# Routing of a finished batch: four attention pairs instead of three, and one VectorE operation per step

**Profile.** The page is one execution under the profiler, slowest core; times in us unless marked ns, Lnnn a source line. Parts: engine busy times, 40 slices in busy tenths (PEclk is TensorE's granted clock), DMA queues, the critical chain, the costliest instruction groups (busy, mean ns, idle before and its releaser), DMA issues. The chain is left out here.

```text
span 2260.7 us, 47341 instructions
## 1 busy us (share of the span) xinstructions
PE 2160.3 (96%) x13613; PEld 1934.9 (86%) x13613; DVE 1635.7 (72%) x4579; ACT 1277.5 (57%) x2771; POOL 856.0 (38%) x1030
## 2 busy tenths in 40 slices
PE   7999999999999999999999999999999999869996
PEld 6899999988888999898888998888899998659985
DVE  5777777778777777777777777787777776655557
ACT  4555555555645555556555556556555555526654
POOL 3333333324326333234245333343363332354454
PEclk9999999999999999999999999999999999789998
DMA  3001000010001100100002000100010000233453
GB/s 102 19 19 37 19 19 19 19 34 20 20 15 40 57 19 19 34 25 20 12 23 72 19 19 19 38 16 20 20 58 19 19 14 5 73 99 123 123 185 105
DMA packets 96532, 92.43 MB, mean 41 GB/s; under 512 B 7528, under 2 KB 87928, under 8 KB 96344
## 3 DMA queue, kind: packets, MB, share of 16 engines
q1 hardware_dynamic: 89864, 72.40, 10.8%
q0 software_dynamic: 6480, 17.77, 2.1%
HBM read 66.07 MB, written 24.07 MB: 40 GB/s over the span
## 5 line engine op out<-in xcount | busy, mean ns | idle before, releaser
L1033 POOL TENSOR_SCALAR probs<-probs,inverse 128x128 f32<-128x128 f32 (+7 forms) x512 | 381.9, 748 | 793.7 <-DVE inverse L957 793.1
L874 ACT ACTIVATE probs<-banks,shift 128x128 f32<-128x128 f32 (+7 forms) x512 | 379.2, 741 | 266.9 <-DVE shift L951 262.5
L880 ACT ACTIVATE probsT_high<-turnP 128x512 fp32r<-128x512 f32 (+2 forms) x640 | 322.8, 531 | 180.9 <-PE turnP L808 173.7
L961 DVE TENSOR_TENSOR probsT_low<-turnP,probsT_high 128x512 fp32r<-128x512 f32 (+2 forms) x640 | 375.4, 604 | 21.1 <-ACT probsT_high L880 15.5
L808 PE MATMUL turnP<-ident,probs 128*128 128x128 f32 x2304 | 339.3, 272 | 0.3 <-issue 0.3
L948 DVE TENSOR_REDUCE row_max<-banks 128x1 f32<-128x128 f32 (+6 forms) x448 | 307.4, 686 | 0.0
L808 PEld LDWEIGHTS turnP<-ident,probs 128*128 128x128 f32 x2304 | 276.0, 140 | 31.0 <-issue 0.5
L727 PE MATMUL unitP<-probsT_high,v_low 128*128 128x512 f32 (+2 forms) x640 | 252.7, 395 | 12.0 <-DVE probsT_low L961 11.4
L798 PE MATMUL banks<-kT_high,qT_high 128*128 128x512 f32 (+2 forms) x768 | 235.6, 361 | 11.1 <-DVE qT_low L927 3.8
L727 PE MATMUL unitP<-probsT_low,v_high 128*128 128x512 f32 (+2 forms) x640 | 230.5, 360 | 0.0
L727 PE MATMUL unitP<-probsT_high,v_high 128*128 128x512 f32 (+2 forms) x640 | 230.1, 360 | 0.0
(11 more groups left out here) (263 smaller groups left out, 5240.2 us busy)
## 6 DMA issues: line engine op xcount, KB each, us to landing
x_stage<-x_disp SPq DMA_DIRECT2D x71, 129.0 KB
raw_wqk<-in_L_attn_w_q SPq DMA_DIRECT2D x66, 128.0 KB, 2.2
raw_wqk<-in_L_attn_w_k SPq DMA_DIRECT2D x66, 128.0 KB, 2.3
raw_wv<-in_L_attn_w_v SPq DMA_DIRECT2D x33, 256.0 KB, 2.9
raw_wo<-in_L_attn_w_o SPq DMA_DIRECT2D x32, 256.0 KB, 2.6
w_routed<-y_rows SPq DMA_DIRECT2D x8, 1024.0 KB, 13.7
x_stage<-in_L_attn_query SPq DMA_DIRECT2D x4, 1024.0 KB, 5.5
stream<-in_L_attn_query SPq DMA_DIRECT2D x4, 1024.0 KB, 5.6
```

The source lines that it names most:

```text
L874: act.activation(probs[quad][:, i, 0:keys], slot[:, at0:at0 + keys], ACT.Exp, bias=shift[:, row:row + 1], scale=SCALE, accum_out=row_sum[: ...
L880: act.activation(high, source, ACT.Copy).then_inc(turn_high, 1)
L961: dve.tensor_tensor(low, source, high.bitcast(F32), ALU.subtract).then_inc(turn_low_done, 1)
L1033: pool.tensor_scalar(r, r, inverse[:, row:row + 1], 1.0, ALU.mult, ALU.mult).then_inc(divided, 1)
```

**Timings so far.**

| | before |
|---|---|
| time, median of three runs | 2262.32 us |
| time of the profiled execution | 2262.44 us |
| its span in the profile | 2260.7 us |
| granted TensorE clock, mean | 0.984 |
| TensorE (PE) busy | 2160.3 us, 96% |
| TensorE weight loads (PEld) | 1934.9 us, 86% |
| VectorE (DVE) busy | 1635.7 us, 72% |
| ScalarE (ACT) busy | 1277.5 us, 57% |
| GpSimd (POOL) busy | 856.0 us, 38% |

**Computes.**

```python
out = attn @ w_o + b_o                       # attn: 16 heads of softmax(mask(q k^T)) v
x = layernorm(query + out)
scores = softmax(x @ W_router, axis=-1)      # 8 experts
topk_vals, topk_idx = top_k(scores, 2)
combine = einsum('bsk,bske->bse', topk_vals, one_hot(topk_idx, 8))
h = silu(einsum('td,edh->eth', xf, We_gate)) * einsum('td,edh->eth', xf, We_up)
y_all = einsum('eth,ehd->etd', h, We_down)
routed = einsum('etd,te->td', y_all, combine)
shared = silu(x @ Ws_gate) * (x @ Ws_up) @ Ws_down
out = layernorm(x + routed + shared)
```

**Change tried.** The routing of a batch now takes four pairs. The first is as before. The second keeps the turns and the logits. The shift before the softmax, the softmax and the picks move to the third, the shift as two parts and the picks as 15, each of one VectorE operation, four steps apart. Ranks, slots and the sending of the rows move to the fourth, the slots as six parts three steps apart. The wait on the semaphore that links two such operations stands ahead of the second one instead of right behind the first. The loops that ran over the other pairs start one pair later. After the attention, the routing of the last batch issues the same operations in the same order.

```diff
-VECTOR_LAG = {"stats": 0, "moments": 0, "row": 3.0, "logit": 2.0, "shift": 0, "pick": 0, "rank": 2.0, "slots": 0, "x": 0, "q": 3.0, "k": 3.0, "v": 3.0, "o": 2.0, "score": 1.0, "inverse": 5.0, "turn": 2.5, "unit_end": 1.5}
+VECTOR_LAG = {"stats": 0, "moments": 0, "row": 3.0, "logit": 2.0, "shift": 0, "pick": 0, "rank": 2.0, "place": 0, "x": 0, "q": 3.0, "k": 3.0, "v": 3.0, "o": 2.0, "score": 1.0, "inverse": 5.0, "turn": 2.5, "unit_end": 1.5}
...
-        insert(46.5, dict(kind="shift"))
-        insert(49.5, dict(kind="softmax"))
-        for part in range(4):
-            insert(53.5 + 5 * part, dict(kind="pick", part=part))
     if route == 3:
+        for part in range(2):
+            insert(2.5 + 5 * part, dict(kind="shift", part=part))
+        insert(11.5, dict(kind="softmax"))
+        for part in range(15):
+            insert(16.5 + 4 * part, dict(kind="pick", part=part))
+    if route == 4:
         insert(6.5, dict(kind="rank", bank=1, banks=1, frees=("a_placed", 1)))
-        insert(12.5, dict(kind="slots"))
+        for part in range(6):
+            insert(10.5 + 3 * part, dict(kind="place", part=part))
...
-    def shift_scores(self, dve, b):
-        self.wait(dve, "a_read", b, 2)
-        self.link(dve, b, 8, dve.reduce_max(self.best[:], self.score[:], AX.X))
-        dve.tensor_tensor(self.score[:], self.score[:], self.over_experts(self.best), ALU.subtract).then_inc(self.sems["a_exp_in"], 1)
+    def shift_scores(self, dve, b, part):
+        if part == 0:
+            self.wait(dve, "a_read", b, 2)
+            dve.reduce_max(self.best[:], self.score[:], AX.X).then_inc(self.sems["a_link"], 1)
+        else:
+            self.wait(dve, "a_link", b, 8)
+            dve.tensor_tensor(self.score[:], self.score[:], self.over_experts(self.best), ALU.subtract).then_inc(self.sems["a_exp_in"], 1)
 
     def exps(self, act, b):
         self.wait(act, "a_exp_in", b, 1)
         act.activation(self.score[:], self.score[:], ACT.Exp).then_inc(self.sems["a_exp_out"], 1)
 
-    def first_of_equal(self, dve, b, k, dst, values, top):
-        order = self.order[:].unsqueeze(1).to_broadcast([P, self.NB, self.E])
-        self.link(dve, b, k, dve.tensor_tensor(dst[:], values[:], self.over_experts(top), ALU.is_equal))
-        self.link(dve, b, k + 1, dve.tensor_tensor(dst[:], dst[:], order, ALU.mult))
-        self.link(dve, b, k + 2, dve.reduce_max(self.best[:], dst[:], AX.X))
-        self.link(dve, b, k + 3, dve.tensor_tensor(dst[:], dst[:], self.over_experts(self.best), ALU.is_equal))
+    def first_of_equal(self, dve, b, part, dst, values, top):
+
+        if part == 0:
+            return dve.tensor_tensor(dst[:], values[:], self.over_experts(top), ALU.is_equal)
+        if part == 1:
+            order = self.order[:].unsqueeze(1).to_broadcast([P, self.NB, self.E])
+            return dve.tensor_tensor(dst[:], dst[:], order, ALU.mult)
+        if part == 2:
+            return dve.reduce_max(self.best[:], dst[:], AX.X)
+        return dve.tensor_tensor(dst[:], dst[:], self.over_experts(self.best), ALU.is_equal)
 
     def pick_part(self, dve, b, part):
-        score, first, rest, pick = self.score, self.first_hot, self.rest, self.pick
+
+        score, first, rest, pick, linked = self.score, self.first_hot, self.rest, self.pick, self.sems["a_link"]
         if part == 0:
             self.wait(dve, "a_exp_out", b, 1)
-            self.link(dve, b, 9, dve.reduce_sum(self.total[:], score[:], AX.X))
-            self.link(dve, b, 10, dve.reciprocal(self.total[:], self.total[:]))
-            self.link(dve, b, 11, dve.tensor_tensor(score[:], score[:], self.over_experts(self.total), ALU.mult))
-        elif part == 1:
-            self.link(dve, b, 12, dve.reduce_max(self.top1[:], score[:], AX.X))
-            self.first_of_equal(dve, b, 13, first, score, self.top1)
+            dve.reduce_sum(self.total[:], score[:], AX.X).then_inc(linked, 1)
+            return
+        self.wait(dve, "a_link", b, 8 + part)
+        if part == 1:
+            dve.reciprocal(self.total[:], self.total[:]).then_inc(linked, 1)
         elif part == 2:
-            self.link(dve, b, 17, dve.scalar_tensor_tensor(rest[:], first[:], -4.0, score[:], ALU.mult, ALU.add))
-            self.link(dve, b, 18, dve.reduce_max(self.top2[:], rest[:], AX.X))
+            dve.tensor_tensor(score[:], score[:], self.over_experts(self.total), ALU.mult).then_inc(linked, 1)
         elif part == 3:
-            self.first_of_equal(dve, b, 19, pick, rest, self.top2)
+            dve.reduce_max(self.top1[:], score[:], AX.X).then_inc(linked, 1)
+        elif part < 8:
+            self.first_of_equal(dve, b, part - 4, first, score, self.top1).then_inc(linked, 1)
+        elif part == 8:
+            dve.scalar_tensor_tensor(rest[:], first[:], -4.0, score[:], ALU.mult, ALU.add).then_inc(linked, 1)
+        elif part == 9:
+            dve.reduce_max(self.top2[:], rest[:], AX.X).then_inc(linked, 1)
+        elif part < 14:
+            self.first_of_equal(dve, b, part - 10, pick, rest, self.top2).then_inc(linked, 1)
+        else:
             dve.tensor_tensor(self.hot[:, 0:self.NB, :], pick[:], first[:], ALU.add).then_inc(self.sems["a_hot"], 1)
...
-        self.wait(dve, "a_placed", b, 1)
-        self.link(dve, b, 23, dve.tensor_copy(self.run[:], self.posn[:, NB, :]))
-        self.link(dve, b, 24, dve.tensor_tensor(self.prod[:], self.first_hot[:], self.posn[:, 0:NB, :], ALU.mult))
-
-    def place_slots(self, dve, b):
-        self.link(dve, b, 25, dve.reduce_sum(self.slot[:, 0, :], self.prod[:], AX.X))
-        self.link(dve, b, 26, dve.tensor_tensor(self.prod[:], self.pick[:], self.posn[:, 0:self.NB, :], ALU.mult))
-        self.link(dve, b, 27, dve.reduce_sum(self.slot[:, 1, :], self.prod[:], AX.X))
-        dve.tensor_copy(self.slot_index[:], self.slot[:]).then_inc(self.sems["a_slots"], 1)
+
+    def place_part(self, dve, b, part):
+
+        linked = self.sems["a_link"]
+        if part == 0:
+            self.wait(dve, "a_placed", b, 1)
+            dve.tensor_copy(self.run[:], self.posn[:, self.NB, :]).then_inc(linked, 1)
+            return
+        self.wait(dve, "a_link", b, 22 + part)
+        if part == 1:
+            dve.tensor_tensor(self.prod[:], self.first_hot[:], self.posn[:, 0:self.NB, :], ALU.mult).then_inc(linked, 1)
+        elif part == 2:
+            dve.reduce_sum(self.slot[:, 0, :], self.prod[:], AX.X).then_inc(linked, 1)
+        elif part == 3:
+            dve.tensor_tensor(self.prod[:], self.pick[:], self.posn[:, 0:self.NB, :], ALU.mult).then_inc(linked, 1)
+        elif part == 4:
+            dve.reduce_sum(self.slot[:, 1, :], self.prod[:], AX.X).then_inc(linked, 1)
+        else:
+            dve.tensor_copy(self.slot_index[:], self.slot[:]).then_inc(self.sems["a_slots"], 1)
...
-    ROUTE_STEPS = [attention_schedule(route=k)[0] for k in (1, 2, 3)]
+    ROUTE_STEPS = [attention_schedule(route=k)[0] for k in (1, 2, 3, 4)]
...
-                        if part == 3:
+                        if part == ROUTES:
                             send_half(route, 0, 0)
...
-                        for part in (1, 2, 3):
+                        for part in range(1, ROUTES + 1):
...
```

More of the change, by code:

```diff
@@ L978, in run @@
                             elif kind == "shift":
-                                rt.shift_scores(dve, route)
+                                rt.shift_scores(dve, route, s["part"])
                             elif kind == "pick":
@@ L983, in run @@
                                 rt.place_run(dve, route, slot)
-                            elif kind == "slots":
-                                rt.place_slots(dve, route)
+                            elif kind == "place":
+                                rt.place_part(dve, route, s["part"])
                     run(0, BEFORE, 0)
@@ L1674, in _ @@
                 rt.read_logits(dve, LAST, 1, logitB[:, BANK // 2:])
-                rt.shift_scores(dve, LAST)
+                rt.shift_scores(dve, LAST, 0)
+                rt.shift_scores(dve, LAST, 1)
                 low("T", 1)
-                rt.pick_part(dve, LAST, 0)
+                for part in range(0, 3):
+                    rt.pick_part(dve, LAST, part)
                 chunk(1, 0)
                 add_shared(0)
-                rt.pick_part(dve, LAST, 1)
+                for part in range(3, 8):
+                    rt.pick_part(dve, LAST, part)
                 chunk(1, 1)
                 low("T", 2)
-                rt.pick_part(dve, LAST, 2)
+                for part in range(8, 10):
+                    rt.pick_part(dve, LAST, part)
                 chunk(1, 2)
-                rt.pick_part(dve, LAST, 3)
+                for part in range(10, 15):
+                    rt.pick_part(dve, LAST, part)
                 chunk(2, 0)
@@ L1688, in _ @@
                 rt.place_run(dve, LAST, rankB[:])
-                rt.place_slots(dve, LAST)
+                for part in range(6):
+                    rt.place_part(dve, LAST, part)
```

**Forecast.** It took TensorE to bound the kernel during the attention, with VectorE having 14.1 us to spare per pair. Saving 3 x (3.4 - 0.6) = 8.4 us, plus 0.3 us after the attention, gave 2253.6 us, range 2250.5 to 2258.5 us.

**After the run.** The kernel now needs 0.62% less time.

| | before | after |
|---|---|---|
| time, median | 2262.87 us (2261.46 to 2270.33) | 2249.65 us (2247.65 to 2253.57) |
| ratio, 95% interval | | 0.9938 (0.9924 to 0.9952) |
| profiled execution, its span | 2262.44 us, 2260.7 us | 2248.8 us, 2247.1 us |

The kernel became 13.2 us faster by the medians of five runs each, 0.62% by the ratio, and 13.6 us by the spans of the two profiled executions.

What follows compares the result with a forecast made beforehand.

Steps and rivals of the forecast that it cites:

- The cause: Routing under the attention: grouped picks hold VectorE 1.9 and 2.5 us, so TensorE idles 3.4 us for each of three batches.
- the size of the sum: Three batches routed under the attention: 3 x (3.4 - 0.6) = 8.4 us saved, plus 0.3 us after the attention.
- I leave 0.6 us of residual waits for each batch: Routing under the attention: single operations mostly vanish in VectorE's 14.1 us slack, leaving 0.6 us of 3.4 us per batch.
- The way to the other side: Among scores and turns, single operations delay low halves: half of 23 at 0.36 us, three batches, 12.4 us; about 2264.5 us.
- the idle time of TensorE: At the picks under the attention: 2.5 us for turned probabilities plus 0.9 us for q per batch, 10.2 us in all.
- I add only 0.3 us there: Routing after the attention: the order is unchanged, so only 0.3 us is saved.

**Why the prediction was right in direction and too small.**

**The cause was right, and it is shown.** Routing's picks were four blocks of three, five, two and five VectorE operations, each waiting for the one ahead of it. The two longest held VectorE for 1.9 and 2.5 us, and TensorE stood idle 3.4 us for each of three batches waiting for VectorE's low halves. With all of them written as single operations between other work these waits are gone: over the span, TensorE's waits for the low halves of turned probabilities and of q fell from 15.2 to 5.1 us, 10.1 of the 13.6 us by which the traced execution became shorter. Splitting alone, with routing left in three pairs, took 2249.39 us, as fast as the whole change with 2249.65 us. With four pairs but the blocks kept, the kernel took 2259.07 us, and TensorE waited 2.8 us for each batch again. So the main cause of the gain is that the blocks were split. (Splitting includes that no wait stands right behind an operation any more; single operations with the waits left there were not run.)

**The fourth pair is worth nothing that can be measured.** With each wait that links two operations moved ahead of the second one, blocks in four pairs took 0.9968 of the time before (0.9954 to 0.9983), blocks in three pairs 0.9977 (0.9967 to 0.9986), and TensorE waits the same 2.8 us at each batch's picks. Single operations in four pairs took 0.9938 (0.9924 to 0.9952), in three 0.9930 (0.9914 to 0.9947).

**A part of the change that the prediction passed over is worth about a third of the gain.** The prediction spoke only of splitting the blocks. Moving only these waits, with blocks and three pairs kept, gave 0.23% (0.14 to 0.33%) of the whole 0.62%, about 5 us. In its trace it saves 0.6 us of waits at the picks of each batch, 3.4 to 2.8 us, which makes 1.8 us. That trace has one fall of the clock behind the picks and one where a new batch's operands are made, where the kernel before has three and none; what such a fall costs stands below. The 1.8 us and 1.5 us for one fall fewer make up all but 0.2 of the 3.5 us by which its span is shorter than before's; the rest of the 5 us isn't settled.

**The step that failed is the size of the sum, in three terms.**

- "I leave 0.6 us of residual waits for each batch": none was left at the picks, so the sum was 1.8 us short. The prediction priced a single operation at 0.36 us, the distance of two linked ones. Put between operations that don't depend on it, one holds VectorE for 0.13 us (693.06 to 693.19 us in the trace of after). The way to the other side, half of 23 operations exposed at 0.36 us, did not come about: at the picks no such wait is left.
- It counted the idle time of TensorE and not the clock that follows. Before, each of the three routed batches shows a stretch in which the granted clock fell to the lower of its two levels, 1.2 GHz, behind the wait at the picks (0.64 of full speed as the mean from 1613 to 1616 us, 1.00 from 1616 us on). Matmuls of 512 columns then start 0.43 us apart and not 0.23 us. After, these three falls are gone, but two new ones stand where the operands of a new batch are made, at a wait of 2.6 us that before has too, at full clock. From the row statistics of one routed batch to those of the next, before takes 477.9 us twice and after 474.5 and 474.6 us, one fall in each: only the waits differ, by about 3.4 us. The last such interval, from batch 2 to the batch routed behind the attention, is 420.6 us before and 415.7 us after: 3.4 us of waits, and 1.5 us that remain for the one fall that before has and after has not. The blocks in three pairs with the waits moved bear this out: with 2.8 us of waits and no fall this interval took 418.5 us there, 2.8 us more than after. A wait does not always bring a fall: with four pairs and blocks, waits of 2.0 us stand at the picks and the clock is full.
- "I add only 0.3 us there" for the part behind the attention, whose operations stay in the same order. In the profiled executions it gave 3.6 us up to the last batch's first rank matmul (49.2 us before, 45.6 us after, from that batch's first row statistics) and took 1.0 us back later. The 3.6 us can't be put down to the change. Five traces have the changed code behind the attention, and the same stretch took 45.6 us with the whole change, 47.2 us with single operations in three pairs, 47.2 us with blocks in four, 49.0 us with blocks in three and the waits moved, and 49.7 us with nothing but a start some 6 us later. In the last, the clock's low level falls on most of the router's logits (one starts every 0.21 us), and with the whole change mostly behind them (0.11 us). So a large part of the profiled gain in this term was luck; what decides where the low level falls isn't shown.

By these terms the two profiled spans add up: 10.1 us of waits and 1.5 us for a clock fall, less 0.6 us for a later first routing, and 3.6 less 1.0 us behind the attention make the measured 13.6 us. The 1.5 us is itself the remainder of one of these stretches, so the sum tests the other terms and not that one.

The Trainium skill, in "TensorE: Matmul & The Clock Gate", section "What's actually happening", says that the same kernel shows different numbers of slow matmuls from run to run, by where a free-running observation of the engine's activity happens to stand at its start. The traces fit it, with 45.6 to 49.7 us for the same code in the stretch behind the attention, but don't show the reason.

**What stays open.** Each kernel has one trace, so how many falls of the clock a typical execution has wasn't measured. Executions of the changed kernel spread over 5.9 us, which is of the size of a few such falls. The mean granted clock of single executions is on record, and it goes with the time: of 26 executions of the kernel before, those at 0.981 took 2266.54 to 2267.83 us and those at 0.985 or 0.986 took 2259.91 to 2262.87 us, about 1.2 us for each 0.001. The mean over the 26 is 0.9829, and 0.9854 over the five of the changed kernel. By that slope some 3 us of a typical gain go with the clock, twice the 1.5 us of the traced pair. This is an estimate, and whether the removed waits raised the clock isn't shown.

**What to carry to other kernels.**

When the bottleneck engine waits for short moments on another engine that has time to spare on average, look in that engine's timeline for a run of dependent small operations just ahead of the wait; interleave them singly with independent work, and put each wait ahead of the operation that needs it, not behind the one that signals. Room must be there, but it need not be a stage of its own: the same pair was enough here. Count a removed gap of TensorE at its length, and widen the range by one or two clock falls of about 1.5 us, which came and went between these traces.

**What the hardware showed unexpectedly.**

A VectorE operation of 0.22 us that the next one waits for costs 0.36 to 0.39 us from start to start, and 0.13 us where the next one doesn't need its result. Even an independent next operation pays when the wait stands in front of it: the low half of q began 0.45 us after the last pick of its block with the wait between them (643.05 and 643.50 us before), and 0.14 us after it with the wait moved. The Trainium skill, in "VectorE: DVE Perf Modes", section "The DRAIN you can't avoid", reports that eight copies with a semaphore after each take as long as eight with one at the end, so that the semaphore costs nothing extra. For these small operations the measurement differs and decides: the wait on it cost about 0.3 us.

Some VectorE operations lasted until GpSimd was done. A subtraction of 64 values on each partition, 0.22 us under the attention, took 2.52 us before, 0.87 us after and 2.92 us with the later start, behind the attention. In each case it ended within 0.1 us of the end of an instruction of GpSimd, which runs two in a row of about 3.15 us each: before they run from 1947.46 to 1953.77 us and the subtraction ends at 1953.85 us. Before, the router's logits come late by a low clock, the subtraction meets the second of the two instead of the first, and TensorE then waits 2.7 us for its next operand, against 1.4 us after.

The fourth block of picks shows the same on a small scale. Three of its operations took 0.47, 0.62 and 0.37 us, where their like in the second block took 0.24, 0.22 and 0.23 us:

```profile
650.94 0.62 DVE L369 TENSOR_TENSOR a_pick<-a_pick,a_order 128x64 f32<-128x64 f32 x1
652.07 0.37 DVE L371 TENSOR_TENSOR a_pick<-a_pick,a_best 128x64 f32<-128x64 f32 x1
```

GpSimd worked from 648.72 to 652.38 us with hardly a break, and it rested during the second block from 642.09 us on. So about 0.8 us of the 2.5 us for which the fourth block held VectorE isn't the links. That GpSimd stretched these operations was not tested by a run.
